# The clip of p behind the turn of the high lanes

**Profile.** One profiled execution on the slowest core, in us unless ns is written; L12 is line 12 of the kernel. 1 busy time (PEld: TensorE's weight loads), 2 busy tenths in 40 slices (PEclk: granted clock), 3 DMA queues, 4 the chain that ended last, 5 costly groups with the idle time before them and its releaser, 6 DMA issues.

```text
span 6735.2 us, 720527 instructions
## 1 busy us (share of the span) xinstructions
PE 6688.0 (99%) x327680; PEld 6340.8 (94%) x327680; DVE 5540.6 (82%) x33302; ACT 1307.0 (19%) x6164; POOL 1237.3 (18%) x3588
## 2 busy tenths in 40 slices
PE   8999999999999999999999999999999999999999
PEld 7999999999999999999999999999999999999999
DVE  7888888888888888888888888888888888888888
ACT  2111111111111111111111111111111111111111
POOL 1111111111111111111111111111111111111111
PEclk9999999999999999999999999999999999999999
DMA  0000000000000000000000000000000000000000
GB/s 30 5 5 6 5 5 5 6 5 5 5 5 6 5 5 5 6 5 5 5 5 6 5 5 5 5 6 5 5 5 6 5 5 5 5 6 5 5 5 5
DMA packets 39463, 37.90 MB, mean 6 GB/s; under 512 B 4640, under 2 KB 37408, under 8 KB 39456
## 3 DMA queue, kind: packets, MB, share of 16 engines
q1 hardware_dynamic: 39456, 37.80, 1.8%
HBM read 21.01 MB, written 16.78 MB: 6 GB/s over the span
## 4 chain that ended last, share of the span: by engine, by line
PE 99%; issue 0%; DVE 0%; SPq 0%; DMA 0%; POOL 0%; POOLq 0%
PE lanes L175 59%; PE lanes L184 41%; DMA bias_col<-in_L_cond_bias 0%; DVE parts L328 0%; DVE left L325 0%; SPq L152 0%; SPq L153 0%; SPq L150 0%; POOL last_force L291 0%; POOLq L52 0%; DVE p L389 0%; DVE p L320 0%; DVE turned L362 0%; DVE bias_wide L317 0%
## 5 line engine op out<-in xcount | busy, mean ns | idle before, releaser
L175 PE MATMUL lanes<-whole,act_words 128*8 128x128 f32 x131072 | 4338.2, 273 | 40.6 <-DVE parts L328 27.2
L175 PEld LDWEIGHTS lanes<-whole,act_words 128*8 128x8 f32 x131072 | 3190.2, 89 | 386.4 <-ACT act_words L241 341.5
L184 PE MATMUL lanes<-parts,act_words 128*24 128x128 bf16 x196608 | 3495.9, 219 | 2.4 <-issue 2.4
L184 PEld LDWEIGHTS lanes<-parts,act_words 128*24 128x24 bf16 x196608 | 3197.8, 93 | 3.6 <-issue 2.8
L362 DVE STREAM_TRANSPOSE turned<-lanes 128x128 f32<-128x128 f32 x4096 | 1280.8, 313 | 482.1 <-PE lanes L175 398.8
L241 ACT ACTIVATE act_words<-Q 128x32 f32<-128x32 f32 x3072 | 704.9, 229 | 4004.6 <-DVE Q L381 4004.6
L334 DVE TENSOR_TENSOR act_words<-act_words 128x32 f32<-128x32 f32 x4097 | 873.7, 213 | 533.6 <-ACT act_words L241 520.9
L340 DVE TENSOR_TENSOR act_words<-act_words 128x32 f32<-128x32 f32 x4097 | 738.3, 180 | 0.0
L368 DVE TENSOR_REDUCE current<-turned 128x32 f32<-128x96 f32 x2048 | 543.0, 265 | 0.0
L385 DVE SCALAR_TENSOR_TENSOR m<-p,Q 128x64 f32<-128x64 f32 x2048 | 455.2, 222 | 106.6
L241 ACT ACTIVATE act_words<-U 128x32 f32<-128x32 f32 x1024 | 234.8, 229 | 1404.8 <-DVE U L381 1404.8
(11 more groups left out here) (32 smaller groups left out, 2101.8 us busy)
## 6 DMA issues: line engine op xcount, KB each, us to landing
x_in<-in_x SPq DMA_DIRECT2D x128, 128.0 KB, 2.1
out<-x_out SPq DMA_DIRECT2D x128, 128.0 KB, 1.7
whole<-in_L_cond_coupling SPq DMA_DIRECT2D x8, 256.0 KB, 5.8
rows<-in_L_cond_coupling SPq DMA_DIRECT2D x8, 256.0 KB, 5.9
Q<-in_cond SPq DMA_DIRECT2D x1, 32.0 KB, 1.7
bias_col<-in_L_cond_bias SPq DMA_DIRECT2D x1, 4.0 KB, 6.2
```

The lines of the kernel that those rows point to most:

```text
L175: mm = eng.matmul(lanes[0][j * LANES:j * LANES + B, :], act_words[s % 2][:, k, 0, :], whole[:, k, j, :, :].rearrange("p c i -> p (c i)"), ...
L184: mm = eng.matmul(lanes[1][j * LANES:j * LANES + PARTS * B, :], held, parts[w][:, k, j, :, :].rearrange("p c i -> p (c i)"), start=(k, w) ...
```

**Old kernel.**

| what | value |
|---|---|
| median of 3 runs | 6738.38 us |
| profiled execution: own time, span | 6737.03 us, 6735.2 us |
| granted TensorE clock | 1.00 |
| TensorE busy, share of the span | 6688.0 us, 99% |
| VectorE busy | 5540.6 us, 82% |
| ScalarE, GpSimd busy | 1307.0 us (19%), 1237.3 us (18%) |
| idle of the weight loads ahead of L175 | 386.4 us, of it 341.5 us until a tanh L241 |
| chain that ended last | TensorE 99% of it: L175 59%, L184 41% |
| clip L495, 31 steps | 188 ns each; only `force` L260 on GpSimd waits for it |
| one step in the timeline | TensorE's first low group begins at 3407.87 and again at 3420.96 us |
| `force` L260, and its reader `ends[0]` L357 | 3408.25 us (0.34 us long); 3409.59 us |
| first seven high groups of the new step | weight loads from 3408.64 us on |

**Computes.**

```python
def _derivative(q, p, drive, coupling, bias):
    i_couple = jnp.tanh(q) @ coupling.T
    dq = q - q ** 3 / 3.0 - p + drive + i_couple + bias
    dp = EPSILON * (q + ALPHA - BETA * p)
    return (dq, dp)
def _rk4_step(q, p, drive, coupling, bias):
    ...
    q_next = q + DT / 6.0 * (dq1 + 2 * dq2 + 2 * dq3 + dq4)
    p_next = p + DT / 6.0 * (dp1 + 2 * dp2 + 2 * dp3 + dp4)
    q_next = jnp.clip(q_next, -CLAMP, CLAMP)
    p_next = jnp.clip(p_next, -CLAMP, CLAMP)
    return (q_next, p_next)
# scan over the 512 steps from q = p = cond; out = x + the q of every step
```

**Patch.** The high turn of the last stage is issued in front of the clip of p, and the clip behind it. No operation is added, removed or resized.

```diff
                 make_rest(0, 0, after)
+                take_lanes(1, 3, step)
                 eng.wait_ge(p_open_ready, step)
                 eng.tensor_scalar(p0[:, :, :], p_open[:, :, :], -CLAMP - SHIFT, CLAMP - SHIFT,
                                   ALU.max, ALU.min).then_inc(p0_ready, 1)
-                take_lanes(1, 3, step)
                 make_last(0, 0, after)
                 sum_parts(3, after)
                 add_lanes(1, 3, step, after)
```

**Estimate beforehand.** TensorE, busy 99% of the span, was taken to bound the kernel; 0.00 to +0.01 us a step, times 512, gave 0 to 5 us: 6740 us predicted, range 6730 to 6754.

**Effect.** About level: a run takes 0.25% less time than it did.

The changed kernel takes 6720.64 us, the median of 12 runs (6719.9 to 6722.8), beside 6737.11 us for the kernel before, also of 12 runs (6736.72 to 6738.66). The ratio is 0.9975, 95% interval 0.9966 to 0.9984: faster by 16.5 us, a quarter of a per cent, or 0.032 us in each of the 512 steps. The prediction of no change, with a range of 6730 to 6754 us, missed.

The account below looks back on a forecast made before the run.

Parts of the forecast that it names:

- this branch sets the pace: Last stage, high lanes: tanh ends at 3409.11 and the second low group's weight loads begin at 3409.16, hard behind it.
- the clip takes its 0.11 us wherever it stands: VectorE, last stage: clip at 3408.14 takes 0.11 us, last part follows at 3408.25, and everything from there on stays put.
- the earlier turn is worth nothing in itself: Turn up to 0.11 us earlier frees the high bank sooner, but nobody waits: TensorE comes at about 3408.64.
- the later force is harmless: GpSimd's force moves back 0.23 us and ends at 3408.82, long before its reader at 3409.59; disturbing sum and add possible.

**Why the prediction was wrong.**

**The main cause.** In the last stage, a chain on VectorE and ScalarE (turn of the high lanes, sum of their three parts, add, tanh) sets when TensorE can begin the second low group of the next step. The clip of p was in that chain. In front of the turn it delayed everything behind it by 0.11 us; behind the turn by 0.07 us, 0.04 us less. The high tanh ended 1.31 us after the first split of the low words before and 1.27 us after, the second low group started 1.36 and 1.32 us after it, and most steps took 13.05 us where they had taken 13.08 us. Over 512 steps 0.03 us is 15 us, and 16.5 us were measured. Lengthening the same chain alone shows that it is what counts: with one more clip behind the turn, all else as in the changed kernel, the kernel took 6767.08 us (the kernel before 6740.34 us in the same rounds), and the 0.09 us that the add came later appeared whole in TensorE's second low group.

**That this branch sets the pace: right.** The forecast held that the second low group starts hard behind the high tanh, by 0.05 us. This held in the changed kernel and in the one with the second clip. It matters that the profile's lists don't show it: they name no releaser for that small wait, and TensorE reads 99% busy. The idle ahead of these loads fell by 14.1 us, of it only 1.6 us in the part with a named releaser.

**That the clip takes its 0.11 us wherever it stands: wrong, and this is the step that failed.** The forecast put the turn 0.11 us earlier, which held, the clip 0.23 us behind the turn, which held too, and the last part of the low words 0.11 us behind the clip, so that nothing from there on moved. The last part came 0.07 us behind the clip. The clip itself took 153 ns and not 188. The reason can be read from the kernel before. A VectorE instruction that waits for nothing starts 0.08 us before the end of the one ahead of it: the turn 0.11 us behind the start of the 0.19 us long clip, the last part 0.23 us behind the start of the 0.31 us long turn. The last part stood right behind the turn and took only 0.15 us, where it takes 0.18 us in other places, so the next could have started 0.07 us behind it. But the next was the sum, which also needs the turn's end. It began 0.34 us after the turn's start, which is the turn's 0.31 us and 0.03 us more, and the high add stands the same 0.03 us behind the end of the sum that it waits for. So 0.04 us of the quick place were spent waiting for the turn. The clip, which needs nothing from the turn, fills them. The forecast saw that the sum stood hard behind the end of the turn, and gave it no weight; it was the gap that the change used. That the place and not the instruction is quick shows in the kernel with two identical clips in a row behind the turn: 0.07 us for the first, 0.10 us for the second. What inside the engine makes the place quick was not shown.

**That the earlier turn is worth nothing in itself: right.** TensorE came to the high bank that the turn frees 0.77 us behind the first low group, before and after. With the turn as early as in the changed kernel and the add later, by the second clip, the kernel was slower than before.

**That the later force is harmless: nearly right.** It was named among the ways to a slower time. Held back alone, in the kernel before, it cost 6.6 us of span (ratio 1.0011, interval 1.0001 to 1.0021): the high add, which starts while the force runs, was held until 0.06 us behind the force's end and took 0.21 and not 0.19 us. In the changed kernel this add has a mean of 203 ns instead of 192 ns: about 0.01 us a step is given back, 0.011 x 512 = 5.6 us at most. It was smaller than the gain.

**The size of the gain is capped.** In the changed kernel it is 2.04 us from the first low group to the second high group, and in the stage behind it 2.03 us, with the same matmuls; before the change it was 2.07 us in this place. With the clip behind the sum, the add 0.06 us earlier still, it stayed at 2.04 us and the kernel took 6724.72 us; with the clip ahead of the first split of the low words it stayed at 2.04 us and the kernel took 6719.89 us (the kernel before 6740.34 us in the same rounds). What is left there is TensorE's own work. The 6690 to 6712 us expected for these two kernels made the same mistake in the other direction: a shorter chain was priced at full length without the work that takes over behind it.

**What to carry to other kernels.**

An instruction that moves does not carry its cost with it: write out the starts of everything behind it for both orders, and look for a place where the next one waits for a result that the moved one doesn't need. In a loop of 512 steps, 0.01 us on the chain is 5 us, and here 0.03 us was the whole outcome, so a forecast of "no change" needs the distances of starts to be good to that, and rows from the place itself, not a typical distance. Then compare the stage with its undisturbed sisters: their pace, here 2.03 us against 2.07, says how much a shorter chain can bring before the busy engine's own work takes over.

**What the runs showed of the hardware.**

- A VectorE instruction that waits for nothing started 0.07 to 0.08 us before the end of the one ahead of it: 0.11 us behind a 0.19 us clip, 0.23 us behind the 0.31 us turn, 0.07 us behind a 0.15 us clip, 0.10 us behind a 0.18 us clip, 0.17 us behind a last part of 0.25 us. One that needs the result of the one ahead started 0.03 us behind its end (the high add behind the sum). Right behind the 128x128 turn the clip took 0.15 us and not 0.18 to 0.20, and that is why it cost 0.07 us there and 0.10 or 0.11 us elsewhere; what makes it short there was not shown. The Trainium skill, "VectorE: DVE Perf Modes", section "Two Vector instructions with no wait between them", says that what it calls a held instruction starts only when every earlier one has finished. The overlaps in these traces fit instructions that are not held. Its section "The DRAIN you can't avoid" says that the next operation doesn't issue until the pipe is empty, and that a next one that isn't held starts earlier; the second half of that is what is seen here.
- GpSimd's force, 0.32 to 0.34 us long, holds a VectorE instruction that starts behind its start until 0.04 to 0.06 us behind its end: the final clip of q took 0.36 and not 0.20 us, the last part of the low words 0.25 and not 0.15 us, the high add 0.21 and not 0.19 us. So the price goes by how much of the force is left when they start. The last part that started together with the force, at 3408.25 us in the kernel before, took its 0.15 us, and the sum was not held at all (0.27 us under the force there, 0.26 us without it in the kernel with the clip behind the sum). The Trainium skill, "GPSIMD Engine Reference", section "Specifications", says that GpSimd shares its SBUF interfaces with VectorE, with contention for instructions in a two-port mode or with two SBUF inputs. The last part and the add have two such inputs and the sum has one, which fits; the clip of q has one as well and fits only if it ran in a two-port mode, which the profile doesn't name.
- TensorE swallows a small earlier start: with the second low group 0.04 us earlier (1.22 instead of 1.26 us), its weight loads took 0.83 us and not 0.78, and what follows began at the same 2.04 us.
